# Second attention's row maxima: from a TensorE transpose and a ScalarE copy to a transposing DMA, with wider copies and rewritten engine orders

## The chip, the cores and the metric

One core of a Trainium2 chip runs the whole program. The metric is device time in microseconds of one execution; the profile gives the span from the first to the last instruction, and the start and duration of each instruction on each engine: PE (TensorE), PEld (its weight loads), ACT (ScalarE), DVE (VectorE), POOL (GpSimd) and SP (SyncE, which here only issues DMAs).

## What is computed

Two layers over x of shape (8, 256, 128): each a cross attention with 16 heads and then a mixture of experts. The change lies in the second layer's attention, whose core is:

```python
# latents x and context ctx, 256 rows each per batch; head width 64, 16 heads
q = rmsnorm(layernorm(x) @ Wq)                            # per head
k, v = rmsnorm(kv_in @ Wk), kv_in @ Wv                    # kv_in: 256 ctx rows and 256 latent rows
scores = q @ k.T * 64 ** -0.5                             # 256 x 512 for each head
probs = softmax(where(mask, scores, -inf))                # the maximum of each row is subtracted first
x = x + (probs @ v) @ Wout + bout
```

## The kernel before

The program runs five stages one behind the other. The fourth, `attend_layer1`, stands between 435 and 915 us of the span. Its work is cut into 16 units: 8 batches times two halves of 8 heads. A unit has four pairs of heads, and 6 tiles of 128 rows (four of k, two of q). Products are made from f16 high and low halves: q and k go to "stacked" tiles (`q_stack`, `k_stack`: high and low on 128 partitions), and the high half is also kept by itself in `q_high`, `k_high`, with extra rows for the mask and for the row's negative maximum.

Each engine works through a list of events written out by hand: `CYCLE` holds one turn's order, `OPENING` the start. An event is a name and a number; `<` means that it belongs to the next unit, `<<` to the one after that, `>` to the one before. `program` (L1312) unrolls them. The events that matter here:

- `k`, `q`, `v`: projections on PE (three matmuls, L1580 to 1582), and what ACT and DVE do with them. `nw`, `norm`, `hi`, `low` on POOL (some `hi` on ACT): the norm of a tile and its split in high and low, into `natural`.
- `turn` (SP, L1467): a transposing DMA of one tile of `natural` (128x1024 f16) into a stack. `copy` (SP, L1479, L1481): a DMA that copies the stack's high half into `k_high` or `q_high`, one tile at a time, six a unit. `mask`: two small loads.
- `r` (16 a unit): PE multiplies q_high and k_high for 128 rows (`rows`, L1619), DVE takes the negative maximum of each row into `neg_max` (L1883). The first `r` of a unit waits for all six copies.
- `m` (4 a unit, one per pair of heads): PE transposes `neg_max` (128x4, f32) into a PSUM bank (L1605), ACT copies it to `neg_rows` as f16 (L1765), SP places those rows in `q_high` (L1490). So the score matmul subtracts the maximum by itself.
- `s` (16): PE's score matmuls (L1639, L1640, four a group). The first of a pair waits for the pair's placed maxima (`max_in`). `h`, `f`: ACT's exponentials. `L` (DVE) and `P` (POOL): their low halves. `w` (8): PE weighs the values. `n` (DVE), `a` (PE, ACT): divide and transpose. `o`: output projection (L1682).

The events k, q, v, o, m and a share two PSUM banks (`MISC`). All DMAs of the stage are issued by SP, in its order; a wait there holds all that stands behind it.

Of the kernel before, what the change touches and what calls it, by code (L numbers as in the profile page):

```python
# [667 lines left out]
def experts_layer0(nc, io, keep):  # L668


    with ExitStack() as ctx:
# [1924 lines left out]
```

## Time and profile before

| | |
|---|---|
| median of three runs | 1052.38 us (1045.96 to 1055.06) |
| profiled execution, its own time | 1056.8 us |
| its span | 1055.0 us |
| mean granted TensorE clock | 0.929 of 2.4 GHz |
| PE, DVE, ACT, POOL busy, share of the span | 85, 74, 70, 62% |
| second attention | about 435 to 915 us |

A share of busy time is an average over stages with different limits, so the stage's own windows are read below. Matmuls are pipelined: the duration of one is longer than the distance to the next, and what one occupies is read from the starts.

### The profile page before, as it was taken

The numbers are of one execution on the slowest core, as the hardware profiler recorded it, in microseconds if no ns is written. First come the engines' busy times: TensorE is split into PE (matmuls) and PEld (weight loads), VectorE is DVE, ScalarE is ACT, GpSimd is POOL, SyncE is SP. The second block draws the span as 40 slices with busy tenths as digits, with TensorE's granted clock in tenths as the row PEclk, the third lists the DMA queues.
The fourth block names the chain that finished last, engine by engine and source line by source line (L and its number), as shares of the span: only waits on it lengthen the run. The fifth ranks groups of instructions, "written<-read, shape, count | busy, mean of one in ns | idle before, by whom it ended". The sixth has DMA issues, their size and how long they took to land. (4 is left out here: it accounts for less than half of the span.)

```text
span 1055.0 us, 25389 instructions
## 1 busy us (share of the span) xinstructions
PE 894.6 (85%) x8803; PEld 580.0 (55%) x8803; DVE 784.4 (74%) x1785; ACT 733.9 (70%) x1523; POOL 651.1 (62%) x650
## 2 busy tenths in 40 slices
PE   2779998845799998469999999999999989689986
PEld 1346666632444444116777777677777766544565
DVE  7857886655766667789889898889989976467541
ACT  2257778858855555569999999899999976461132
POOL 4134454433277887359889888888998872211525
PEclk9889999976799999679999999999999998779888
DMA  7402111022000000064555555655555650150250
GB/s 275 99 2 32 19 16 16 1 61 111 9 23 22 22 23 1 1 119 85 90 85 91 82 90 92 91 92 92 91 93 91 92 86 8 39 237 1 73 140 25
DMA packets 177615, 71.66 MB, mean 68 GB/s; under 512 B 156536, under 2 KB 174439, under 8 KB 176686
## 3 DMA queue, kind: packets, MB, share of 16 engines
q1 hardware_dynamic: 176072, 67.49, 32.1%
q0 software_dynamic: 1440, 2.82, 0.7%
q8 instruction: 61, 1.00, 0.4%
q14 instruction: 42, 0.34, 0.1%
HBM read 26.44 MB, written 8.77 MB: 33 GB/s over the span
## 5 line engine op out<-in xcount | busy, mean ns | idle before, releaser
L1883 DVE TENSOR_REDUCE e_neg_max<-e_row_scores 128x1 f32<-128x512 f32 x256 | 167.1, 683 | 32.2 <-PE e_row_scores L1619 31.6
L1561 POOL TENSOR_TENSOR e_p_lo<-e_probs,e_p_hi 128x1024 f16<-128x1024 f32 x64 | 136.1, 2127 | 66.4 <-ACT e_p_hi L1786 37.2
L1786 ACT ACTIVATE e_p_hi<-e_scores 128x512 f16<-128x512 f32 x256 | 145.7, 598 | 1.7 <-PE e_scores L1640 1.5
L406 POOL TENSOR_TENSOR b_p_lo<-b_probs,b_p_hi 128x512 f16<-128x512 f32 x64 | 73.9, 1154 | 96.9 <-ACT b_probs L557 96.0
L1639 PE MATMUL e_scores<-e_q_stack,e_k_stack 128*128 128x256 f16 x512 | 122.5, 273 | 3.2 <-DVE e_p_lo L1890 2.0
L1640 PE MATMUL e_scores<-e_q_high,e_k_high 128*128 128x256 f16 x512 | 122.1, 272 | 0.0
L800 POOL TENSOR_TENSOR c_h_lo<-c_hidden,c_h_hi 128x512 f16<-128x512 f32 x68 | 78.6, 1156 | 52.7 <-ACT c_h_hi L1008 51.4
L1661 PE MATMUL e_mix<-e_v_cols,e_p_hi 128*128 128x65 f16 x1024 | 108.2, 193 | 2.4 <-DVE e_attended L1902 1.4
L1662 PE MATMUL e_mix<-e_v_cols,e_p_hi 128*128 128x64 f16 x1024 | 108.4, 196 | 0.0
L1663 PE MATMUL e_mix<-e_v_cols,e_p_lo 128*128 128x65 f16 x1024 | 107.9, 192 | 0.0
L1619 PE MATMUL e_row_scores<-e_k_high,e_q_high 65*128 65x512 f16 x256 | 87.0, 387 | 20.1 <-DMA e_q_high<-e_q_stack 19.4
L1556 POOL TENSOR_TENSOR e_natural<-e_raw,e_natural 128x512 f16<-128x512 f32 x90 | 102.5, 1160 | 0.6 <-ACT e_natural L1735 0.6
L1661 PEld LDWEIGHTS e_mix<-e_v_cols,e_p_hi 128*128 128x128 f16 x1024 | 95.9, 96 | 10.9 <-issue 2.5
L1662 PEld LDWEIGHTS e_mix<-e_v_cols,e_p_hi 128*128 128x128 f16 x1024 | 95.6, 97 | 7.9 <-issue 0.6
L1663 PEld LDWEIGHTS e_mix<-e_v_cols,e_p_lo 128*128 128x128 f16 x1024 | 95.8, 100 | 0.0
L1890 DVE TENSOR_TENSOR e_p_lo<-e_scores,e_p_hi 128x512 f16<-128x512 f32 x128 | 85.7, 682 | 12.1 <-ACT e_scores L1793 12.1
L589 DVE TENSOR_REDUCE b_neg_max<-b_row_scores 128x2 f32<-128x512 f32 x128 | 82.5, 684 | 15.5 <-PE b_row_scores L423 13.2
L1535 POOL TENSOR_TENSOR e_raw<-e_raw,e_inv 128x512 f32<-128x512 f32 x90 | 91.9, 1042 | 1.2
L554 ACT ACTIVATE b_p_hi<-b_scores 128x1024 f16<-128x1024 f32 x64 | 65.7, 1027 | 35.9 <-PE b_scores L443 34.0
L1057 ACT ACTIVATE c_gated<-c_gate_ps 128x512 f32<-128x512 f32 x64 | 38.2, 597 | 64.6 <-PE c_gate_ps L848 64.6
L1143 DVE TENSOR_TENSOR c_upped<-c_up_ps,c_gated 128x512 f32<-128x512 f32 x64 | 44.3, 691 | 46.6 <-PE c_up_ps L848 46.6
L1798 ACT ACTIVATE e_probs<-e_scores 128x512 f32<-128x512 f32 x128 | 76.4, 602 | 1.5 <-PE e_scores L1640 1.5
(398 smaller groups left out, 2693.2 us busy)
## 6 DMA issues: line engine op xcount, KB each, us to landing
e_k_high<-e_k_stack SPq DMA_DIRECT2D x64, 128.0 KB
e_q_high<-e_q_stack SPq DMA_DIRECT2D x32, 128.0 KB
w<-in_w SPq DMA_DIRECT2D x2, 2048.0 KB, 10.3
c_w<-in_w SPq DMA_DIRECT2D x17, 192.0 KB, 2.4
placed_scratch<-in_no_rows SPq DMA_DIRECT2D x1, 2313.0 KB, 18.8
a_mask_q<-in_mask_q SPq DMA_DIRECT2D x4, 512.0 KB, 7.9
a_mask_k<-in_mask_k SPq DMA_DIRECT2D x1, 2048.0 KB, 14.0
parts_scratch<-a_parts SPq DMA_DIRECT2D x8, 256.0 KB, 2.3
```

The costliest lines, as they stand in the source:

```text
L1535: nc.gpsimd.tensor_tensor(raw[par][:, j], raw[par][:, j], bc(inv[:, HU * j:HU * j + HU], (P, HU, D1), 2), ALU.mult).then_inc(normed, 1)
L1556: nc.gpsimd.tensor_tensor(natural[:, j, :, at], raw[u % 2][:, j], natural[:, j, :, hi], ALU.subtract).then_inc(low_done, 1)
L1561: nc.gpsimd.tensor_tensor(p_lo[q % 2][1][:], probs[:], p_hi[q % 2][1][:], ALU.subtract).then_inc(lo_done[1], 1)
L1619: pe.matmul(row_scores[n % RBANKS][:], q_high[par][0:MASK1 + 1, h, P * qt:P * qt + P], k_high[par][0:MASK1 + 1, h, :], start=True, stop=Tr ...
L1639: pe.matmul(out, k_stack[par][:, h, cols], q_stack[par][:, h, :], start=(kt % 2 == 0), stop=False, skip_group_check=True)
L1640: mm = pe.matmul(out, k_high[par][:, h, cols], q_high[par][:, h, :], start=False, stop=True, skip_group_check=True)
L1661: pe.matmul(out, p_hi[buf][head][:, kt, at], values[:, 0:D1 + 1], start=first, stop=False, skip_group_check=True)
L1662: pe.matmul(out[:, 0:D1], p_hi[buf][head][:, kt, at], values[:, D1 + 1:2 * D1 + 1], start=False, stop=False, skip_group_check=True)
L1663: mm = pe.matmul(out, p_lo[buf][head][:, kt, at], values[:, 0:D1 + 1], start=False, stop=last, skip_group_check=True)
L1786: act.activation(p_hi[q % 2][head][:, at, :], bank[:], ACT.Exp).then_inc(exp_done, 1)
L1883: dve.tensor_reduce(neg_max[q % 2][:, i % 4:i % 4 + 1], row_scores[n % RBANKS][:], AX.X, ALU.max, negate=True).then_inc(max_done, 1)
L1890: dve.tensor_tensor(p_lo[q % 2][0][:, at, :], scores[n % SBANKS][:], p_hi[q % 2][0][:, at, :], ALU.subtract).then_inc(lo_done[0], 1)
```

## The change

The transposes of the maxima leave PE, and the copies of them leave ACT. `neg_max` becomes a 128x128 f16 tile of which four columns are written, cleared once at the start. A new SP event `mt` transposes it by DMA into `max_t`; `m` then waits for that and places its first four rows. The copies of the high halves take two tiles at a time: three a unit. `m` no longer uses the shared PSUM banks. All orders are rewritten for this, and a third table, `CLOSING`, gives the last two units an order of their own.

```diff
 CYCLE = {
     "PE": (
-        "r8 k1<< w5> r9 s0 m1 s1 k2<< r10 r11 k3<< w6> s2 w7> m2 q0<< q1<< s3 s4 w0 s5 a2> r12 r13 a3> s6 v0< o0> r14 s7 "
-        "r15 v1< w1 s8 s9 s10 m3 r0< r1< a0 v2< r2< w2 v3< r3< s11 s12 w3 r4< s13 m0< k0<<< r5< r6< s14 a1 s15 w4 r7<"
+        "r8 s0 r9 s1 s2 r10 k1<< k2<< r11 w5> s3 k3<< r12 r13 q0<< s4 w6> w7> s5 q1<< a2> r14 r15 s6 s7 w0 a3> w1 s8 s9 "
+        "a0 s10 v0< w2 o0> s11 r0< r1< v1< r2< r3< v2< s12 w3 r4< s13 s14 r5< a1 v3< s15 r6< r7< k0<<< w4"
     "ACT": (
-        "k1<< f15> m1 h0 h1 f0 k2<< k3<< f1 m2 f2 q0<< h2 q1<< h3 f3 h4 a2> f4 a3> ln0<< ln1<< ln2<< h5 v0< f5 h6 f6 "
-        "hi0<< f7 v1< h7 h8 h9 m3 f8 f9 a0 v2< hi1<< f10 h10 v3< f11 h11 h12 f12 m0< h13 k0<<< f13 h14 h15 a1 f14"
+        "f15> h0 h1 f0 f1 k1<< k2<< h2 h3 f2 k3<< q0<< h4 f3 f4 h5 q1<< f5 h6 h7 f6 f7 a2> a3> h8 ln0<< ln1<< a0 ln2<< h9 "
+        "f8 f9 v0< f10 h10 h11 hi0<< hi1<< f11 v1< v2< h12 f12 h13 h14 f13 a1 f14 v3< h15 k0<<<"
     "DVE": (
-        "r8 r9 k1<< n2> r10 r11 L0 k2<< k3<< L1 n3> q0<< gain0<< gain1<< q1<< clamp0<< L2 r12 r13 v0< L3 r14 o0> r15 n0 "
-        "v1< r0< r1< L4 L5 r2< r3< v2< v3< r4< n1 L6 r5< r6< k0<<< r7< L7"
+        "k0<< r9 r10 L0 L1 r11 n2> k1<< k2<< r12 r13 k3<< gain0<< n3> L2 q0<< gain1<< L3 q1<< n0 clamp0<< r14 r15 L4 L5 "
+        "v0< o0> r0< r1< r2< r3< v1< v2< n1 L6 r4< r5< L7 r6< r7< v3< r8<"
     "POOL": (
-        "low0< hi2< hi3< P2> low1< low2< low3< hi4< P3> norm5< hi5< low4< low5< P0 nw0<< norm0<< norm1<< norm2<< norm3<< "
-        "P1 norm4<<"
+        "P2> hi2< low1< norm4< hi3< low2< low3< hi4< P3> norm5< low4< hi5< low5< P0 P1 nw0<< norm0<< norm1<< norm2<< "
+        "norm3<< low0<<"
     "SP": (
-        "turn0< turn1< mask0< m1 turn2< turn3< copy0< copy1< turn4< turn5< m2 copy2< copy3< copy4< copy5< m3 m0<"
+        "turn0< mt1 turn1< turn2< m1 turn3< mt2 turn4< turn5< m2 copy0< mask0< copy1< copy2< mt3 m3 mt0< m0<"
...
 OPENING = {
...
     "SP": (
-        "mask0.0 turn0.0 turn1.0 turn2.0 turn3.0 copy0.0 copy1.0 turn4.0 turn5.0 copy2.0 copy3.0 copy4.0 copy5.0 turn0.1 "
-        "turn1.1 m0.0 copy0.1 copy1.1 turn2.1 turn3.1 m1.0 m2.0 turn4.1 turn5.1 mask0.1 copy2.1 copy3.1 copy4.1 copy5.1 "
-        "m3.0 m0.1"
+        "turn0.0 turn1.0 turn2.0 turn3.0 turn4.0 turn5.0 mask0.0 copy0.0 copy1.0 copy2.0 turn0.1 turn1.1 mask0.1 mt0.0 "
+        "turn2.1 turn3.1 m0.0 mt1.0 turn4.1 turn5.1 m1.0 mt2.0 copy0.1 copy1.1 copy2.1 m2.0 mt3.0 m3.0 mt0.1 m0.1"
...
+CLOSING = {
...
+        "a3.13 r14.14 r15.14 s7.14 w0.14 w1.14 s8.14 s9.14 s10.14 a0.14 o0.13 v1.15 r0.15 r1.15 w2.14 r2.15 r3.15 w3.14 "
...
+        "turn0.15 turn1.15 mt1.14 turn2.15 turn3.15 m1.14 mt2.14 turn4.15 turn5.15 m2.14 copy0.15 copy1.15 copy2.15 "
+        "mask0.15 mt3.14 m3.14 mt0.15 m0.15 mt1.15 m1.15 mt2.15 m2.15 mt3.15 m3.15"
...
-MISC = ("k", "q", "v", "o", "m", "a")
+MISC = ("k", "q", "v", "o", "a")
...
-        neg_max = [sb(f"neg_max{i}", [P, 2 * QT], F32) for i in range(2)]
-        neg_rows = [sb(f"neg_rows{i}", [2 * QT, P], F16) for i in range(2)]
+        neg_max = [sb(f"neg_max{i}", [P, P], F16) for i in range(2)]
+        max_t = [sb(f"max_t{i}", [P, P], F16) for i in range(2)]
...
-            def copy_high(u, j):
+            def copy_high(u, i):
...
-                sp.wait_ge(turned[j % 2], turned_at(u, j))
-                if u and j == 0:
+                for j in (2 * i, 2 * i + 1):
+                    sp.wait_ge(turned[j % 2], turned_at(u, j))
+                if u and i == 0:
...
-                t = j if j < KT else j - KT
-                cols = slice(P * t, P * t + P)
-                if j < KT:
+                if i < PLACES:
+                    cols = slice(2 * P * i, 2 * P * i + 2 * P)
                     dma = sp.dma_start(k_high[par][0:D1, :, cols], k_stack[par][0:D1, :, cols])
                 else:
-                    dma = sp.dma_start(q_high[par][0:D1, :, cols], q_stack[par][D1:P, :, cols])
+                    dma = sp.dma_start(q_high[par][0:D1], q_stack[par][D1:P])
...
-                use = uses[("m", p, q // PU)]
-                sp.wait_ge(misc_taken[use.bank], use.after)
-                sp.dma_start(row, neg_rows[q % 2][:]).then_inc(max_in[q % 2], 16)
+                sp.wait_ge(max_in[q % 2], 32 * (q // 2) + 16)
+                sp.dma_start(row, max_t[q % 2][0:2 * QT, :]).then_inc(max_in[q % 2], 16)
+
+            def turn_max(q):
+
+                sp.wait_ge(max_done, 4 * (q + 1))
+                if q >= 2:
+                    sp.wait_ge(max_in[q % 2], 32 * (q // 2))
+                sp.dma_start_transpose(max_t[q % 2][:], neg_max[q % 2][:]).then_inc(max_in[q % 2], 16)
...
-            def turn_max(q):
-                bank, ready = emptied(("m", q % PU, q // PU))
-                pe.wait_ge(max_done, 4 * (q + 1))
-                pe.transpose(bank[0:2 * QT, 0:P], neg_max[q % 2][:], ident32[:]).then_inc(ready, 1)
...
-                    pe.wait_ge(high_in, 64 + 16 * 6 * (u + 1))
+                    pe.wait_ge(high_in, 64 + 16 * 3 * (u + 1))
...
-                    pe.wait_ge(max_in[q % 2], 16 * (q // 2 + 1))
+                    pe.wait_ge(max_in[q % 2], 32 * (q // 2 + 1))
...
-            def take_max(q):
...
-                act.copy(neg_rows[q % 2][:], bank[0:2 * QT, 0:P]).then_inc(taken, 1)
...
+                dve.memset(neg_max[par][:].bitcast(F32), 0.0).then_inc(cleared, 1)
...
-                    use = uses[("m", (q - 2) % PU, (q - 2) // PU)]
-                    dve.wait_ge(misc_ready[use.bank], use.ready)
+                    dve.wait_ge(max_in[q % 2], 32 * (q // 2))
```

## Rows read from the trace of the kernel before

**Rows 1.** Busy us (x instructions) by stretch, two of 13 units, all 13 summed; last: PEclk, DMA share, GB/s.
```profile
662.56:692.56 30.00, 27.84 (x332) 20.36 (x331) 24.90 (x48) 26.38 (x60) 24.46 (x24) 0.94 0.58 81
...
801.55:827.52 25.97, 25.15 (x324) 18.86 (x322) 23.67 (x46) 25.12 (x58) 23.67 (x23) 1.00 0.53 93
...
sum 356.95, PE 341.21 PEld 255.88 DVE 320.11 ACT 338.37 POOL 316.43; mean PE 26.25 PEld 19.68 DVE 24.62 ACT 26.03 POOL 24.34
```
**Rows 2.** TensorE's timeline: start us, us, operation [idle before <-releaser]; matmuls overlap.
```profile
600.06 0.38 PE L1619 MATMUL e_row_scores<-e_k_high,e_q_high 65*128 65x512 f16 x1
...
600.72 0.27 PE L1639 MATMUL e_scores<-e_q_stack,e_k_stack 128*128 128x256 f16 x1
...
601.16 0.19 PE L1661 MATMUL e_mix<-e_v_cols,e_p_hi 128*128 128x65 f16 x1
...
601.90 0.38 PE L1619 MATMUL e_row_scores<-e_k_high,e_q_high 65*128 65x512 f16 x1
...
602.56 0.27 PE L1605 MATMUL e_misc<-ident,e_neg_max 128*4 128x128 f32 x1
602.66 0.38 PE L1580 MATMUL e_misc<-wkv_hi,ctx_hi 128*128 128x512 f16 x1
...
603.31 0.60 PE L1619 MATMUL e_row_scores<-e_k_high,e_q_high 65*128 65x512 f16 x2
...
651.94 0.60 PE L1619 MATMUL e_row_scores<-e_k_high,e_q_high 65*128 65x512 f16 x2 [1.40 <-DMA e_q_high<-e_q_stack]
...
871.90 1.03 PE L1619 MATMUL e_row_scores<-e_k_high,e_q_high 65*128 65x512 f16 x2 [3.34 <-DMA e_q_high<-e_q_stack]
...
892.96 2.02 PE L1682 MATMUL e_misc<-wout,nrm 128*128 128x128 f32 x16 [0.40 <-ACT nrm L1774]
894.82 0.38 PE L1619 MATMUL e_row_scores<-e_k_high,e_q_high 65*128 65x512 f16 x1
```
**Rows 3.** Waits of TensorE, 497 to 855 us: total us, times, longest.
```profile
PE e_row_scores L1619 <- DMA e_q_high<-e_q_stack: 15.1, 12, 2.2
```
**Rows 4.** ScalarE's timeline around one copy of maxima.
```profile
639.83 0.25 ACT L1765 CAST e_neg_rows<-e_misc 4x128 f16<-4x128 f32 x1
639.99 0.58 ACT L1798 ACTIVATE e_probs<-e_scores 128x512 f32<-128x512 f32 x1
```
**Rows 5.** SP's timeline: the first place of maxima; q turns and q copies of one unit.
```profile
471.15 0.66 SPq L1490 DMA_DIRECT2D e_q_high<-e_neg_rows  x1
...
641.78 3.86 SPq L1467 DMA_TRANSPOSE e_q_stack<-e_natural  x2
...
647.79 1.46 SPq L1481 DMA_DIRECT2D e_q_high<-e_q_stack  x2
```
**Rows 6.** The page: DMA packets of the whole span.
```profile
DMA packets 177615, 71.66 MB, mean 68 GB/s; under 512 B 156536, under 2 KB 174439, under 8 KB 176686
```
**Rows 7.** Line L1467 (issue min/median/max ns; landing), then L366's landing (first attention's rows).
```profile
L1467 SPq DMA_TRANSPOSE e_k_stack<-e_natural x64: 1232/1254/2317, 450.5 to 857.9; - x64
DMA to landing us min/median/max: 3.0/3.6/5.5
...
DMA to landing us min/median/max: 1.6/1.7/1.8
```
**Rows 8.** Line L1490 (issue min/median/max ns), and SP's waits, 497 to 855 us.
```profile
L1490 SPq DMA_DIRECT2D e_q_high<-e_neg_rows x64: 572/634/1270, 471.2 to 898.4; - x64
...
SPq L1490 <- ACT e_neg_rows L1765: 113.8, 26, 9.0
```
**Rows 9.** GpSimd's waits, 497 to 855 us, and two lows of unit 1 in its timeline.
```profile
POOL e_p_lo L1561 <- ACT e_probs L1798: 18.7, 25, 1.3
POOL e_p_lo L1561 <- ACT e_p_hi L1786: 16.6, 12, 3.7
...
471.97 2.27 POOL L1556 TENSOR_TENSOR e_natural<-e_raw,e_natural 128x512 f16<-128x512 f32 x2
```
**Rows 10.** Busy us by stretch (PE, PEld, DVE, ACT, POOL; PEclk, DMA share, GB/s), 870 to 880 us.
```profile
870.00:880.00 10.00, 8.10 (x70) 5.07 (x71) 5.05 (x8) 3.83 (x8) 0.14 (x1) 0.66 0.13 22
```

More of the change, by code:

```diff
@@ L1273 @@
     "PE": (
[4 rows of a table removed]
[4 rows of a table added]
     ),
     "ACT": (
[5 rows of a table removed]
[4 rows of a table added]
     ),
     "DVE": (
[5 rows of a table removed]
[5 rows of a table added]
     ),
     "POOL": (
-        "nw0.0 bias0.0 bias1.0 bias2.0 bias3.0 nw0.1 norm0.1 norm1.1 norm2.1 low0.1 low1.1 norm3.1 hi2.1 hi3.1 norm4.1 "
-        "low2.1 low3.1 hi4.1 norm5.1 hi5.1 low4.1 low5.1 P0.0 nw0.2 norm0.2 norm1.2 P1.0 norm2.2 norm3.2 norm4.2"
+        "bias0.0 bias1.0 nw0.0 bias2.0 bias3.0 nw0.1 norm0.1 norm1.1 norm2.1 low0.1 low1.1 norm3.1 hi2.1 hi3.1 low2.1 "
+        "low3.1 norm4.1 hi4.1 norm5.1 hi5.1 low4.1 low5.1 nw0.2 norm0.2 norm1.2 norm2.2 P0.0 norm3.2 P1.0 low0.2"
     ),
     "SP": (
-        "mask0.0 turn0.0 turn1.0 turn2.0 turn3.0 copy0.0 copy1.0 turn4.0 turn5.0 copy2.0 copy3.0 copy4.0 copy5.0 turn0.1 "
-        "turn1.1 m0.0 copy0.1 copy1.1 turn2.1 turn3.1 m1.0 m2.0 turn4.1 turn5.1 mask0.1 copy2.1 copy3.1 copy4.1 copy5.1 "
-        "m3.0 m0.1"
+        "turn0.0 turn1.0 turn2.0 turn3.0 turn4.0 turn5.0 mask0.0 copy0.0 copy1.0 copy2.0 turn0.1 turn1.1 mask0.1 mt0.0 "
+        "turn2.1 turn3.1 m0.0 mt1.0 turn4.1 turn5.1 m1.0 mt2.0 copy0.1 copy1.1 copy2.1 m2.0 mt3.0 m3.0 mt0.1 m0.1"
+    ),
+}
+CLOSING = {
[7 rows of a table added]
+    ),
+    "ACT": (
[5 rows of a table added]
+    ),
+    "DVE": (
[4 rows of a table added]
+    ),
+    "POOL": (
+        "low1.15 P2.13 norm4.15 hi2.15 hi3.15 low2.15 low3.15 hi4.15 P3.13 norm5.15 low4.15 hi5.15 low5.15 P0.14 P1.14 "
+        "P2.14 P3.14 P0.15 P1.15 P2.15 P3.15"
+    ),
+    "SP": (
+        "turn0.15 turn1.15 mt1.14 turn2.15 turn3.15 m1.14 mt2.14 turn4.15 turn5.15 m2.14 copy0.15 copy1.15 copy2.15 "
+        "mask0.15 mt3.14 m3.14 mt0.15 m0.15 mt1.15 m1.15 mt2.15 m2.15 mt3.15 m3.15"
     ),
@@ L1312, in program, with listed @@
 def program(engine):
-    first = []
-    for text in OPENING.get(engine, "").split():
-        event, unit = text.split(".")
-        first.append(word(event)[:2] + (int(unit),))
+    def listed(table):
+        events = (text.split(".") for text in table.get(engine, "").split())
+        return [word(event)[:2] + (int(unit),) for event, unit in events]
+    first = listed(OPENING)
     cycle = [word(text) for text in CYCLE[engine].split()]
-    out, seen = list(first), set(first)
+    last = listed(CLOSING)
+    out, seen = list(first), set(first + last)
     for turn in range(min(lag for _, _, lag in cycle), UNITS + max(lag for _, _, lag in cycle)):
@@ L1329, in program @@
             out.append((name, i, u))
-    return out
-MISC = ("k", "q", "v", "o", "m", "a")
+    return out + last
+MISC = ("k", "q", "v", "o", "a")
 Use = namedtuple("Use", "bank ready before after")
@@ L1440, in _ @@
         def _(sp):
-            sp.wait_ge(cleared, 6)
+            sp.wait_ge(cleared, 8)
             for par in range(2):
@@ L1500, in _ @@
                     place_max(PU * u + i)
+                elif name == "mt":
+                    turn_max(PU * u + i)
         @block.gpsimd
@@ L1691, in _ @@
                     rows(u, i)
-                elif name == "m":
-                    turn_max(PU * u + i)
                 elif name == "s":
@@ L1757, in take_values @@
                 act.copy(v_cols[u % 2][:, t, :, 0:D1], heads(bank)).then_inc(v_high, 1)
-            def take_max(q):
-                bank, taken = filled(("m", q % PU, q // PU))
-                if q >= 2:
-                    act.wait_ge(max_in[q % 2], 16 * (q // 2))
-                act.copy(neg_rows[q % 2][:], bank[0:2 * QT, 0:P]).then_inc(taken, 1)
             def take_attended(u, i):
@@ L1807, in _ @@
                     high(u, i)
-                elif name == "m":
-                    take_max(PU * u + i)
                 elif name == "a":
@@ L1856, in low_values @@
                 if u == 0 and t == 0:
-                    dve.wait_ge(cleared, 6)
+                    dve.wait_ge(cleared, 8)
                 dve.wait_ge(v_high, KT * u + t + 1)
```

42 rows, old and new, of tables (CLOSING, OPENING) are left out of this document.

## The prediction

> **What bounds the kernel now.** The page's busy shares are averages over five stages and name no limit, so I read the stage that changes. Its table by units is the view to keep: 13 equal units of the second attention, from one mask load to the next, take 356.95 / 13 = 27.46 us each, and in one TensorE is busy 26.25, ScalarE 26.03, VectorE 24.62 and GpSimd 24.34 us [rows 1]. All four are nearly full. Busy is a union of overlapping durations, so I take what an operation occupies from the starts in TensorE's timeline [rows 2]: a score group 601.16 - 600.72 = 0.44 us, a row-maximum matmul (600.72 - 600.06) - 0.44 = 0.22, a weighing 601.90 - 601.16 = 0.74, a transpose of maxima 602.66 - 602.56 = 0.10, a projection 603.31 - 602.66 = 0.65, an output projection 894.82 - 892.96 = 1.86; for a pair of transposes of attended rows I take two of the kind above, 0.20. One unit has 16, 16, 8, 4, 10, 1 and 4 of these: 7.04 + 3.52 + 5.92 + 0.40 + 6.50 + 1.86 + 0.80 = 26.04 us.
>
> The list of waits gives the rest: in the same units TensorE stands 15.1 us before the first row-maximum matmul of a unit, for the copies of the high halves [rows 3]. That is 1.16 us a unit, and 26.04 + 1.16 = 27.20 of 27.46. So TensorE's own work and this one wait set the period; ScalarE comes second. Long waits may also cost clock: the longest was 2.2 us, and one unit, of 30.00 us, had a granted clock of 0.94 of 2.4 GHz, so part of it ran at 1.2 GHz [rows 1, 3].
>
> **The change part by part.** *Work taken away.* TensorE loses four transposes a unit: 0.40 us. ScalarE loses four copies; the next instruction started 639.99 - 639.83 = 0.16 us after one [rows 4], so 0.64 us a unit. ScalarE is then at 26.03 - 0.64 = 25.39 and TensorE at 26.04 - 0.40 = 25.64: TensorE is the floor, and ScalarE's saving is worth nothing by itself, but leaves room for a tighter order. VectorE only writes its maxima as f16, not f32; I cost that at nothing, under its 27.46 - 24.62 = 2.8 us of cover, which 16 reduces would use up if each grew by 0.18 us. The two added clears stand before the stage's work.
>
> *The copies.* Before, six a unit, about 0.7 us of SP's queue each (1.46 for two); now three. In one unit SP issued the two q turns, a place of maxima and four copies from 641.78 to 647.79 + 1.46 = 649.25, and the row matmul that needs them started at 651.94: 2.7 us behind the last issue [rows 2, 5]. In the new order all three copies come behind turn 5, with m2 ahead of them and two mask loads between: 641.78 + 3.86 + 6 x about 0.63 (the small issue's price [rows 8]) = 649.4, against 649.25. So the queue gains nothing there. Two other things move. r0 of the next unit comes later on TensorE: s11, w2 and a0 now stand ahead of it, v1 behind it, and three transposes of maxima are gone: 0.44 + 0.74 + 0.20 - 0.65 - 0.30 = +0.43 us. And the k copies consist of pieces of 512 bytes instead of 256, the q copy of 4 KB rows; today 156,536 of the program's 177,615 packets are under 512 bytes [rows 6]. If the bytes land at the old pace, the wait keeps 1.16 - 0.43 + 0.15 = 0.9 us; if the new pieces halve the 2.7 us, it goes altogether. I take the middle, 0.45 left: 0.7 us a unit gained. By the Trainium skill (DMA: Bandwidth & Descriptors, Specifications) 512 bytes is the least size for line rate, which no run here shows yet; by it the wait would go and the unit gain 1.16.
>
> *The new path of the maxima.* Before: a transpose on TensorE (0.27 us), a copy on ScalarE (0.25), one small transfer. Now: a transposing transfer of 128x128, a wait of SP for its landing, and the small transfer, all on SP's queue. No row shows a transposing transfer of this size. From below, the first attention's small transfer of such rows: 1.7 us from issue to landing; from above, the turns, eight such blocks each: 3.6 us median, 5.5 the longest [rows 7]. By size it is nearest the small one, by kind the turn; I take 2.3. A pair's chain is then about 1.3 (the fourth reduce behind its matmul: one reduce queued ahead, and itself) + 2.3 + 1.7 + 0.2 = 5.5 us. For pair 0 the cover is what TensorE does from r3 to the next turn's s0: v2, s12, w3, r4, s13, s14, r5, a1, v3, s15, r6, r7, k0, w4, r8 = 3 x 0.65 + 4 x 0.44 + 2 x 0.74 + 5 x 0.22 + 0.20 = 6.5 us. It fits with 1 us to spare; at 3.6 us it is 0.3 too long. Pair 1's last maximum comes at the end of a turn, and s4 stands behind s0 to s3, r9 to r13, k1 to k3, q0 and w5: 1.76 + 1.10 + 2.60 + 0.74 = 6.2 us; but m1 is queued behind turn 2, which waits for GpSimd's low2. Behind the waiting m3 stand mt0, m0 and turn 0 of the next unit; behind m1 stand turns 3 to 5, and so the copies. I put 0.1 us a unit for what sticks out.
>
> *SP's queue.* Today a unit takes 4 x 1.25 + 3.9 for the turns, 6 x 0.7 for copies and 6 x 0.63 for masks and places: 16.9 us; SP also stands 113.8 / 13 = 8.8 us waiting for ScalarE's rows [rows 5, 7, 8]. After: three copies less (-2.1), four transposing issues more, each between 0.63 and 1.25 (+2.5 to 5.0): 17.3 to 19.8, and two landings waited out in full (1.7 to 3.6 each): 20.7 to 27.0. It fills a period near 26 only at its upper end.
>
> *GpSimd* works 24.34 us a unit and waits (18.7 + 16.6) / 13 = 2.7 us for ScalarE [rows 1, 9]. To reach 25.64 its new order (P1 ahead of the norms, low0 last) has to give back 1.4 us of that; if none, it is the limit at 27.0.
>
> *The end and the start.* Before 871.90 TensorE stands 3.3 us for the last copies, and the clock is 0.66 from 870 to 880: two thirds of it at 1.2 GHz, some 3.4 us of work lost [rows 2, 10]. CLOSING keeps r0 of unit 15 behind the copies, so I take 2 of these 6.7. At the start the first place of maxima went out at 471.15 [rows 5]; now m0.0 stands behind turn3.1, which needs GpSimd's low3.1, done at 471.97 + 2.27 = 474.2 [rows 9]: up to 3.4 us later with SP's issue, against three copies less ahead of r0.0. I take +1.
>
> *Sum.* 0.40 + 0.7 - 0.1 = 1.0 us a unit, over 14 units -14; the end -2; the start +1: -15 on the profiled execution's own 1056.8, or 1042. That execution lies 4.4 above the median of the runs (1052.4); from the median the sum gives 1037. I predict 1039, between the two.
>
> **The rivals.**
> *A: the wait for the copies stays.* For it: the last copy is issued 0.15 us later than now, and GpSimd's last low, which starts this chain, has norm4, hi2 and hi3 between P2 and itself that stood ahead of P2. Then 0.40 us a unit count: 14 x 0.4 = 6, so 1046 from the median. Against it: r0's later place.
> *B: the maxima come late, and the kernel is slower.* SP's queue is in order, and the transposing transfer shares DMA engines that are busy 0.53 to 0.58 [rows 1] with turns and copies. At the turns' longest landing, 5.5 us, the chain to s0 is 8.7 us against a cover of 6.5: 2.2 us a unit, 1.1 more than the 0.40 + 0.7 gained: 14 x 1.1 = +15, less the end, 1066; with pair 1 caught too, 1080 and more. It decides from a landing of about 4.4 us on. Against it: half the turns land within 3.6 us with eight times the bytes. The Trainium skill (VectorE: DVE Perf Modes, The three transpose paths, and its rules) leans to this side: TensorE for 128x128 where PSUM will do, 390 ns against 1309 by DMA; no run here shows the second figure.
> *C: the wait goes wholly and the units run at their floor*, 25.64 us; one unit already took 25.97 [rows 1]. 14 x 1.82 = 25 and 4 at the end: 1023. The waits of GpSimd and ScalarE would have to fall in step.
>
> **How the numbers follow.** Forecast (1030 to 1043, its own range) 0.43; A 0.27; B 0.17; C 0.13. About 1% (10 us) is what a measurement of this kernel can tell from no change: its three runs lie 9 us apart. Faster by over 1% (below 1041.9): most of the forecast and C, 0.50; within: the rest of the forecast, and A, 0.33; slower: B, 0.17. The range 1023 to 1062 reaches to C's time and into the lower part of B, and leaves some 2 in 10 outside.
>
> **What would show it.** Right: units of 26.2 to 26.6 us; TensorE's wait for the copies at 0.5 us a unit or less; transposing transfers of the maxima landing in 2 to 3 us; score matmuls hardly waiting for placed maxima. Wrong: score matmuls waiting over 1 us a unit for the small transfer (B); row matmuls still waiting 1 us for the copies (A); GpSimd without waits and the unit at 27 (its order gives nothing back).

## The result, and the profile after

The changed kernel takes 1057.30 us (median of 20 runs, 1053.23 to 1061.66) against 1053.61 us for the kernel before on the same chip: ratio 1.0043, interval 1.0026 to 1.006. I had forecast 1039. The expected 15 us did not come; it is 0.4% slower. The time does lie inside the range that I had stated, 1023 to 1062, but that reached so far up only for rival B, which is not what happened: luck, not a hit. The profiled execution took 1053.89 us, 3.4 under its median.

Two lines of its page, the span and the packets [rows 6]:

```profile
span 1051.7 us, 25184 instructions
...
DMA packets 155342, 73.75 MB, mean 70 GB/s; under 512 B 116856, under 2 KB 151143, under 8 KB 154414
```

Its units, from mask to mask, two of 12 and the sum (columns as in [rows 1]):

```profile
620.69:650.03 29.34, 26.00 (x319) 18.69 (x315) 24.20 (x48) 25.72 (x55) 24.26 (x23) 1.00 0.50 87
650.03:677.19 27.16, 26.53 (x342) 19.48 (x339) 24.53 (x48) 25.81 (x57) 24.25 (x23) 1.00 0.48 94
...
sum 331.16, PE 316.27 PEld 229.03 DVE 293.93 ACT 310.36 POOL 290.57; mean PE 26.36 PEld 19.09 DVE 24.49 ACT 25.86 POOL 24.21
```

331.16 / 12 = 27.60 us a unit, against 27.46 [rows 1]. TensorE's list of waits in these 12 units (511 to 843 us) answers to [rows 3]:

```profile
PE e_row_scores L1655 <- DMA e_q_high<-e_q_stack: 6.9, 8, 2.0
PE e_scores L1675 <- DMA e_q_high<-e_max_t: 4.9, 10, 0.8
PE e_row_scores L1655 <- DVE e_neg_max L1907: 2.5, 12, 0.2
```

The wait for copies fell from 1.16 to 6.9 / 12 = 0.58 us a unit, but two new waits stand beside it: for placed maxima (0.41) and for the reductions (0.21). Wait by wait, the 0.58 us gained at the copies are lost again at the other two (0.62). Where the loop closes is seen on SP. The lines of the new transfer and of the turns (issue ns and landing, as in [rows 7]):

```profile
L1528 SPq DMA_TRANSPOSE e_max_t<-e_neg_max x64: 1095/1178/2464, 469.7 to 893.7; - x64
...
L1499 SPq DMA_TRANSPOSE e_k_stack<-e_natural x64: 1232/1262/2263, 448.9 to 863.6; - x64
...
DMA to landing us min/median/max: 3.0/3.2/4.9
```

A transposing transfer of one 128x128 tile holds SP for 1.18 us, nearly as long as a turn with eight times the bytes (1.26). SP's timeline of one unit, whose first row matmul (r0) started at 656.56 us; `mt` is L1528, `m` L1521, turns L1499, copies L1511 and L1513, masks L1486:

```profile
659.50 2.36 SPq L1528 DMA_TRANSPOSE e_max_t<-e_neg_max  x1
662.97 0.62 SPq L1521 DMA_DIRECT2D e_q_high<-e_max_t  x1
663.70 1.26 SPq L1499 DMA_TRANSPOSE e_k_stack<-e_natural  x1
665.05 1.19 SPq L1528 DMA_TRANSPOSE e_max_t<-e_neg_max  x1
666.35 2.62 SPq L1499 DMA_TRANSPOSE e_k_stack<-e_natural  x2
669.02 0.59 SPq L1521 DMA_DIRECT2D e_q_high<-e_max_t  x1
669.71 1.24 SPq L1499 DMA_TRANSPOSE e_k_stack<-e_natural  x1
671.05 1.19 SPq L1528 DMA_TRANSPOSE e_max_t<-e_neg_max  x1
672.34 3.38 SPq L1499 DMA_TRANSPOSE e_q_stack<-e_natural  x2
675.76 0.58 SPq L1521 DMA_DIRECT2D e_q_high<-e_max_t  x1
676.45 0.68 SPq L1511 DMA_DIRECT2D e_k_high<-e_k_stack  x1
677.19 1.74 SPq L1486 DMA_DIRECT2D e_k_high<-mask_scratch  x2
679.03 0.68 SPq L1511 DMA_DIRECT2D e_k_high<-e_k_stack  x1
679.81 0.58 SPq L1513 DMA_DIRECT2D e_q_high<-e_q_stack  x1
```

The next r0, from TensorE's timeline:

```profile
684.05 0.60 PE L1655 MATMUL e_row_scores<-e_k_high,e_q_high 65*128 65x512 f16 x2 [1.00 <-DMA e_q_high<-e_q_stack]
```

From 663.70 to 680.39 SP issues with hardly a gap, and 3.66 us later r0 starts. A unit of the kernel before (a second profiled execution, r0 at 651.59 and 679.71) looks the same, with other items:

```profile
658.00 0.63 SPq L1490 DMA_DIRECT2D e_q_high<-e_neg_rows  x1
659.51 2.64 SPq L1467 DMA_TRANSPOSE e_k_stack<-e_natural  x2
...
672.51 0.66 SPq L1490 DMA_DIRECT2D e_q_high<-e_neg_rows  x1
673.22 2.58 SPq L1479 DMA_DIRECT2D e_k_high<-e_k_stack  x2
675.85 1.33 SPq L1481 DMA_DIRECT2D e_q_high<-e_q_stack  x2
```

So the period looks like a closed chain. r0 of a unit leads to the last scores (s15) of the unit before it on TensorE and to the maxima on VectorE; s15 frees the k stack for turn0, the maxima free `mt`; SP then works through its list to the last copy, and that copy's landing frees the next r0. SP stands idle too, but at the other end: between the last copy and turn0, where nothing of the next unit may start.

The links can be read one by one in units 4 to 13. In the kernel before, turn0 starts 0.07 us behind the end of s15, and r0 starts 0.05 us behind the landing of the last copy (the last mark on the semaphore that the copies raise), both in all ten units. In the changed kernel r0 starts 0.05 us behind that landing in nine of ten, mt1 0.03 us behind the reduction of r7 in nine, and turn0 0.07 or 0.08 us behind s15 in eight.

Means over units 4 to 12, each start in us after the unit's own r0, worked out from SP's and TensorE's timelines (the kernels are those of the experiments below):

```
                         m0     turn0   mt1    turn2   last copy   next r0
                                                        issued
before                   6.60    8.10    -     12.94    24.61      27.51
changed                  5.50    6.83   8.49   11.27    24.05      27.61
a_free (no mt)           2.94    6.67    -     10.33    23.33      26.98
a_s14                    5.49    6.32   8.65   11.52    24.49      28.06
a_t1                     5.38    6.94   9.86   11.30    24.22      27.85
a_early                  6.70    5.26   8.95   10.32    23.48      27.33
b_wide                   6.46    7.92    -     12.81    23.51      26.85
b_s14                    6.46    7.28    -     12.49    23.13      26.61
```

Against before, turn0 goes out 1.27 us earlier. From turn0 to the last copy SP needs 17.2 us instead of 16.5: mt1 and mt2 add 1.2 us each, the masks 0.5 (1.67 against 1.20), and the three copies fewer take off 2.1. From the end of the last issue to r0 it takes 3.6 us instead of 2.9. What turn0 gained is spent before r0.

The stage in parts, from TensorE's starts, two executions of each kernel (before; changed): from its first projection to s0 of unit 2, 90.0 and 89.3; 91.7 and 91.5. Eleven units from there, 302.2 and 302.4; 303.2 and 305.6. From s0 of unit 13 to the end, 87.9 and 85.1; 81.9 and 82.8. So +1.9, +2.1 and -4.2 us: in these four the stage takes 478.4 us either way. Both profiled executions of before (1056.80 and 1056.16) lie some 3 us above that kernel's median, so the +3.7 us between the medians cannot be placed by them.

### The profile page after: what moved, and what is told of

Its sections match the earlier page's. It is cut to its first block and busy times, and to the rows that moved or that the text cites. A ratio compares the mean times of both kernels' runs of the same rounds, so it can differ in the third digit from the quotient of the medians.

```text
span 1051.7 us, 25184 instructions
## 1 busy us (share of the span) xinstructions
PE 894.7 (85%) x8739; PEld 569.0 (54%) x8739; DVE 780.1 (74%) x1787; ACT 729.5 (69%) x1459; POOL 649.4 (62%) x650
## 5 line engine op out<-in xcount | busy, mean ns | idle before, releaser
L1907 DVE TENSOR_REDUCE e_neg_max<-e_row_scores 128x1 f16<-128x512 f32 x256 | 164.3, 684 | 23.0 <-PE e_row_scores L1655 20.3
L1812 ACT ACTIVATE e_p_hi<-e_scores 128x512 f16<-128x512 f32 x256 | 154.5, 651 | 20.7 <-PE e_scores L1676 17.5
L1698 PE MATMUL e_mix<-e_v_cols,e_p_hi 128*128 128x64 f16 x1024 | 106.0, 195 | 0.0
L1697 PE MATMUL e_mix<-e_v_cols,e_p_hi 128*128 128x65 f16 x1024 | 105.8, 192 | 0.1
L1699 PE MATMUL e_mix<-e_v_cols,e_p_lo 128*128 128x65 f16 x1024 | 105.5, 191 | 0.0
L1824 ACT ACTIVATE e_probs<-e_scores 128x512 f32<-128x512 f32 x128 | 81.9, 668 | 0.2
```

Source lines behind the costliest of these rows:

```text
L1697: pe.matmul(out, p_hi[buf][head][:, kt, at], values[:, 0:D1 + 1], start=first, stop=False, skip_group_check=True)
L1698: pe.matmul(out[:, 0:D1], p_hi[buf][head][:, kt, at], values[:, D1 + 1:2 * D1 + 1], start=False, stop=False, skip_group_check=True)
L1699: mm = pe.matmul(out, p_lo[buf][head][:, kt, at], values[:, 0:D1 + 1], start=False, stop=last, skip_group_check=True)
L1812: act.activation(p_hi[q % 2][head][:, at, :], bank[:], ACT.Exp).then_inc(exp_done, 1)
L1907: dve.tensor_reduce(neg_max[q % 2][:, i % 4:i % 4 + 1], row_scores[n % RBANKS][:], AX.X, ALU.max, negate=True).then_inc(max_done, 1)
```

## The experiments

Names beginning with a start from the changed kernel, with b from the kernel before. Ratios are to the kernel before on the same chip. A period is taken from s0 of unit 2 to s0 of unit 13, divided by 11; a wait "from the starts" is what the distance between two starts has over its shortest.

**The parts alone.** Two-tile copies only:

```diff
-"... turn2< turn3< copy0< copy1< turn4< turn5< m2 copy2< copy3< copy4< copy5< m3 m0<"
+"... turn2< turn3< copy0< turn4< turn5< m2 copy1< copy2< m3 m0<"
```

> The kernel before with the two-tile copies alone: three copies a unit, the first behind turn 3, the other two behind m2, the orders of all other engines as before and the maxima by TensorE and ScalarE. Theory (in the changed kernel wide copies save issues, and what lengthened the stretch from the last turn to r0 from 6.8 to 8.2 us is where the copies stand): with the first copy ahead of turns 4 and 5 the last copy is issued some 1.2 us earlier than before (two issues of 0.6 us fewer behind m2), the wait for copies goes from 1.36 to about 0.6 us a unit, 14 x 0.7 = 10 us: 1043 us, ratio 0.990. Rival (pieces of 512 bytes do not land faster, and the last 256 KB copy brings twice the bytes behind the last issue): the wait stays at 1.2 to 1.5 us a unit, the time within 3 us of 1053.6, ratio 1.000.

1050.54 us, ratio 0.9958 (0.9932 to 0.9984). The period in its profile is 26.87 us, r0's wait 0.90 against 1.36 to 1.43 from the starts in the two profiles of before. Faster, but less than half of what the theory gave. Its profiled execution (span 1041.3) lies some 7 us under its median, so the ratio says more than the period. The last copy is issued 1.1 us earlier and lands later: 3.34 us to r0 against 2.90.

The transposing transfer only, old orders, six copies:

```diff
-"turn0< turn1< mask0< m1 turn2< turn3< copy0< copy1< turn4< turn5< m2 copy2< ... m3 m0<"
+"turn0< mt1 turn1< mask0< m1 turn2< turn3< copy0< copy1< mt2 turn4< turn5< m2 copy2< ... mt3 m3 mt0< m0<"
```

> The kernel before with the transposing transfer alone: maxima by a transfer on SyncE (mt ahead of m, at the old places of m), six copies a unit, the order of all engines as before with TensorE's and ScalarE's steps of the maxima taken out. Theory (TensorE gives back 0.40 us a unit, but each mt costs SyncE 1.1 to 1.2 us, and behind m2 and the mt2 in front of turn 4 the copies are later): copies are issued 1 to 2 us later, r0 waits 2 to 3 us a unit instead of 1.36, the scores wait 0.5 us: slower than before, 1060 to 1075 us. Rival 1 (the issues of mt are covered as the forecast had it): minus 0.40 a unit, 1048 us. Rival 2 (the waits take just what TensorE gives back): 1053 us.

1110.54 us, ratio 1.0504 (1.0471 to 1.0538): slower by 56 us, where at most 21 were expected. TensorE's waits, 497 to 855 us:

```profile
PE e_row_scores L1627 <- DMA e_q_high<-e_q_stack: 28.3, 11, 3.2
PE e_scores L1647 <- DMA e_q_high<-e_max_t: 12.4, 11, 2.5
```

Period 31.06 us. The theory's direction is right (copies and maxima both late), its size was too small.

Both parts, old orders:

> The changed kernel's two paths (two-tile copies and the transposing transfer) in the orders of the kernel before. With the two runs of either part alone (copies alone: period 26.86 us, ratio 0.9958; transfer alone: 31.09 us, ratio 1.050) and the changed kernel this fills the square. Theory (the costs add on SyncE's queue: the transfer lengthens it, the copies shorten it): from 31.09 the copies take 0.6 to 1.8 us, period 29.3 to 30.5 us, 1085 to 1102 us, ratio 1.03 to 1.045; the orders made for it then gave back 2 to 3 us a unit. Rival (copies and transfer are independent of each other's place and the orders do little): the square adds up to what the changed kernel has, 1057 to 1065 us.

1093.10 us, ratio 1.0413 (1.036 to 1.0465), period 29.83. This is inside the theory's range. The orders written for the change thus take back 3.7% (1.0413 to 1.0043); without them the change would be a loss of 4%.

**What the transfer costs.** Left out, and doubled:

```diff
# a_free: m waits for the maxima, places a constant
-                sp.dma_start_transpose(max_t[q % 2][:], neg_max[q % 2][:]).then_inc(max_in[q % 2], 16)
# a_twice: one more, into a tile that nobody reads, ahead of it
+                sp.dma_start_transpose(spare[q % 2][:], neg_max[q % 2][:]).then_inc(max_in[q % 2], 16)
```

> The changed kernel without its transposing transfers: the maxima are still found, and the placing transfer m still waits for them, but places a constant (-8) in their stead, so this part of the computation is left out. Everything else stands as in the changed kernel. It gives the whole price of the transfer, issue, landing and what waits behind it. Theory (SyncE's queue sets the loop): the wait at r0 falls from 0.80 to under 0.2 us, those of s4, s8 and s12 (0.64 us together) to nothing, r2 and r3 keep 0.47 us: period 25.4 + 0.6 = 26.0 us, 14 x 1.55 = 22 us less: 1035 us, ratio 0.982. Rival (the loop through ScalarE and GpSimd or the reductions hold the period): 27.0 us or more, over 1049 us.

1042.90 us, ratio 0.9921 (0.9885 to 0.9957), period 26.96. The transfer's whole price in the changed kernel is 1.0043 - 0.9921 = 1.2%, some 13 us, not 22; the period stops at the rival's 27.0, not at the theory's 26.0. SP's waits in it, 497 to 855 us:

```profile
SPq L1498 <- PE e_scores L1673: 39.8, 13, 3.1
SPq L1499 <- POOL e_natural L1594: 37.8, 41, 3.0
```

Without the transfer SP stands 3.1 us a unit for s15 ahead of turn0, and 2.9 for GpSimd's tiles between the turns. Four transfers a unit, 4.8 us of issue, fill that idle time first; only the rest shows.

> The changed kernel with each transposing transfer issued twice, first into a spare tile that nobody reads: four more issues of about 1.2 us a unit on SyncE. Theory (the issue time on SyncE stands in the chain from the maxima of r4 to r7 over the turns to the copies, two of the four within it): copies land 2.4 us later and the maxima 1.2 us later, the period grows by 2.4 to 3.6 us, 14 x that: 1091 to 1108 us, ratio 1.035 to 1.05. Rival (SyncE has slack, and only the landing of the transfer counts): the second lands some 1 us later, period + 0.5 us or less, at most 1065 us.

1104.93 us, ratio 1.0504 (1.0449 to 1.056), period 31.34: 3.8 us more for four more issues of about 1.2, a little over the theory's 3.6; 3.0 of it lie between turn0 and the last copy. The first set cost 0.6 us a unit, the second 3.8, as if SP's slack in the chain was used up by then. `m` waits for both landings here, so issue and landing are not told apart.

**What the chain is made of.** Three exchanges in the changed kernel:

```diff
# a_r3, TensorE
-r0< r1< v1< r2< r3< v2< s12
+r0< r1< v1< r2< v2< r3< s12
# a_mask, SP
-m1 turn3< mt2 turn4< turn5< m2 copy0< mask0< copy1< copy2<
+m1 mask0< turn3< mt2 turn4< turn5< m2 copy0< copy1< copy2<
# a_copy0, SP
-turn3< mt2 turn4< turn5< m2 copy0< mask0< copy1< copy2<
+turn3< mt2 copy0< turn4< turn5< m2 mask0< copy1< copy2<
```

> The changed kernel with one pair of TensorE's steps exchanged: the second values projection v2 now stands before the fourth row-scores tile r3, not behind it, so that the maximum of r1 has 1.3 us more before its bank is wanted again. Theory (the new order of the steps costs 0.47 us a unit by itself: in the changed kernel's trace r2 and r3 wait 0.09 + 0.38 us in the mean of units 3 to 12 for VectorE's reductions): the wait in front of r3 goes below 0.1 us, and 14 units bring 14 x 0.35 = 5 us: 1052 us, ratio to the kernel before 0.999. Rival (the loop is set elsewhere, by the copies or by GpSimd and ScalarE, and a wait taken away here comes back at r0 or at the scores): r3's wait is gone, but the period stays at 27.60 us and the time at 1057 us, ratio 1.0035.

1060.44 us, ratio 1.0051 (1.0029 to 1.0073). From the starts, r3's wait went from 0.38 to 0.07 us, and 0.29 at a1 and 0.13 at r7 came in its place. The rival: a wait taken off TensorE comes back elsewhere.

> The changed kernel with SyncE's mask step (two issues, 1.62 us at unit 7) moved from between the copies to the place between m1 and turn3, where SyncE waits for a landing anyway. Theory (the copies' wait at r0, 0.80 us a unit in the changed kernel, is what SyncE's queue sets behind turn 5: m2, copy0, mask, copy1, copy2): copy1 and copy2 are issued 1.6 us earlier, the wait at r0 falls to under 0.3 us, 14 x 0.5 = 7 us: 1050 us, ratio 0.997. Rival 1 (the landing of 768 KB behind turn 5 sets it, not the issues): r0 waits 0.6 to 0.8 us as before, the time stays within 2 us of 1057. Rival 2: turn3 is late by the mask's issues, turn 4 and 5 with it, and r0 waits longer: over 1060 us.

1067.29 us, ratio 1.0105 (1.0068 to 1.0143). r0's wait did fall, from 0.80 to 0.44, but by the list of waits (511 to 843 us) placed maxima now cost 1.6 us a unit:

```profile
PE e_scores L1675 <- DMA e_q_high<-e_max_t: 19.5, 17, 2.5
PE e_row_scores L1655 <- DMA e_q_high<-e_q_stack: 3.7, 6, 1.0
```

The time is the second rival's, but not its reason, since r0 waits less. m2 stands behind the mask now, at 20.74 us after r0 instead of 19.28. A second chain runs over it: m2, its landing, s8, s15, the next turn0. Here it is the one that binds: by the starts s8 now waits 1.6 us.

> The changed kernel with the first copy (256 KB of k) issued ahead of turns 4 and 5 instead of behind m2. Theory (the wait at r0, 0.80 us, comes from 768 KB and four issues behind turn 5; with the copies alone in the old orders, where the first copy stands there, it was 0.90 with the stretch from turn 5 shorter): turns 4 and 5 go out 0.7 us later, but one copy less stands behind them; r0's wait goes to 0.4 to 0.6 us, 14 x 0.3 = 4 us: 1053 us, ratio 1.000. Rival 1 (only the end of SyncE's chain counts, and the sum of its issues is the same): r0 waits 0.7 to 0.9 us, 1057 us, ratio 1.004. Rival 2 (m2, now 0.7 us later, is what the scores wait for, as with the mask moved): s8's wait goes from 0.26 to about 1 us, 1065 us.

1072.11 us, ratio 1.0185 (1.0145 to 1.0224). The second rival, and more: r0's wait is nearly gone, s8's is 1.85 us by the starts. One copy, 0.7 us of issue, ahead of m2 put m2 1.6 us later (20.92), since turn 4 took longer as well. Period 29.04.

```profile
PE e_scores L1675 <- DMA e_q_high<-e_max_t: 23.1, 16, 2.7
PE e_row_scores L1655 <- DVE e_neg_max L1907: 2.5, 12, 0.2
PE e_row_scores L1655 <- DMA e_q_high<-e_q_stack: 1.2, 3, 0.6
```

> The changed kernel itself once more, for a second profiled execution: the first was one of its fastest (1053.89 us, 3.4 under its median). Theory (what the executions differ by lies in the unit loop's waits for copies and placed maxima): a time near 1057 shows a period of 27.8 to 28.0 us, with the sum of TensorE's waits 0.2 to 0.4 us a unit over the 2.20 of the first. Rival (they differ outside this stage, in other stages' clock): the period is 27.6 us again, and the rest of the program is longer.

1057.21 us: period 27.78, TensorE's waits 2.37 us a unit against 2.20. Just under the theory's numbers, but in its sense: of the 3.3 us between the two executions 2.4 lie in the eleven units.

> The kernel before once more, for a second profiled execution: the first, 1056.8 us, was 3.2 us over its median of 1053.6. Theory (what executions differ by lies in the waits of the unit loop): a time near 1053 shows a period of 27.2 to 27.3 us and a wait at r0 of 1.1 to 1.2 us instead of 27.47 and 1.36. Rival (it lies in the other stages): 27.4 to 27.5 us again.

1056.16 us: again above the median, with 27.49 us a unit and 1.43 at r0. So it could not tell the two apart.

**The gates of the chain.** turn0 and turn1 overwrite columns that only the even scores of a head read, so they may go after s14:

```diff
# a_s14, and b_s14 on top of b_wide
-                    sp.wait_ge(scored, 16 * (u - 1))
+                    sp.wait_ge(scored, 16 * (u - 1) - (j < PLACES))
# a_t1: SP's order alone
-turn0< mt1 turn1< turn2< m1
+turn0< turn1< mt1 turn2< m1
# a_early: the loosened wait, and
-"turn0< mt1 turn1< turn2< m1 ... mt3 m3 mt0< m0<"
+"turn1< mt1 turn2< m1 ... mt3 m3 mt0< turn0<< m0<"
```

> The changed kernel with one wait of SyncE loosened: the turns of the first two k tiles (turn0, turn1) wait for the scores s14 of the unit before, whose columns they overwrite, instead of s15. Theory (the unit period is a closed chain: s15 releases turn0, from there SyncE issues back to back, turn0 6.8 us after r0, over mt1, turn1 to turn5, mt2, m1, m2, copies and mask to the last copy at 24.0 us, 3.6 us more to the next r0; whatever SyncE saves or adds in this chain is the period's): turn0 goes out at the end of m0, 0.6 to 0.7 us earlier, period down by 0.5 to 0.7 us, 14 x 0.6 = 8 us: 1049 us, ratio 0.996 to 0.998. Rival (turn0 is bound by GpSimd's tiles or mt1 by the reductions of r7, 0.4 us behind): the 0.7 us come back as a wait at mt1 or turn1: 1055 to 1057 us, ratio 1.003.

1059.35 us, ratio 1.0047 (1.0019 to 1.0076): nothing gained. SP's waits, 511 to 843 us:

```profile
SPq L1528 <- DVE e_neg_max L1907: 49.7, 32, 2.3
...
SPq L1498 <- PE e_scores L1676: 0.9, 1, 0.9
```

The wait for s15 is nearly gone (0.9 us, against 8.1 in the changed kernel), and the wait of `mt` for the reductions rose from 38.7 to 49.7. turn0 came 0.5 us earlier, mt1 did not.

> The changed kernel with one exchange on SyncE: turn1 ahead of mt1. With the loosened wait alone turn0 came 0.5 us earlier after r0 (6.32 against 6.83), but mt1 still stood until the reduction of r7, 8.65 us after r0, with turns 1 to 5 and the copies behind it, and nothing was gained. Theory (the gate of the chain is mt1's wait for the maxima of r4 to r7): turn1 follows turn0 at 8.2 us, mt1 comes at 9.6 us without waiting, turn2 at 10.9 instead of 11.3, and all behind it 0.4 us earlier: period down by 0.3 to 0.5 us, 14 x 0.4 = 6 us: 1052 us, ratio 0.997 to 1.000. Rival 1 (m1 is now 1.1 us nearer to its transfer's issue and waits for the landing, so that turn 3 is where it was): 1056 to 1058 us, ratio 1.004. Rival 2 (the scores s4 wait for m1, over 0.8 us): slower, over 1060 us.

1058.26 us, ratio 1.004 (1.0013 to 1.0066): nothing either. mt1 no longer waits (a gap of 0.10 us ahead of it), but turn0 stands for s15, and turn2 is issued at 11.30 us as before. The first rival has the time and turn 3's place (13.47 us after r0, 13.51 in the changed kernel), but not the reason: m1 waits only 0.19 us. The 0.3 us of idle time taken away ahead of mt1 came back as 0.1 us of a later turn0 and 0.2 us of longer issues of turn1 and mt1; why these got longer, no run shows.

> As the run with the loosened wait, and SyncE's order changed where its chain stands idle: turn0 between mt0 and m0 (so that the 1.13 us in which m0 waits for the landing of its transfer are used), and turn1 ahead of mt1. Theory (closed chain through SyncE): turn2 is issued at 9.7 instead of 11.3 us after r0, the chain gets 1.5 to 1.8 us shorter, until the next bound, 26.9 us, which the run without the transfer showed: period 26.9 to 27.1 us, 14 x 0.6 to 0.7 = 9 us: 1048 us, ratio 0.994 to 0.998; the wait at r0 under 0.5 us. Rival 1 (the second chain, m2 to s8 to s15 to turn0, is as long and has its own price): s4 and s8 wait over 0.7 us together and the time is 1054 us or more. Rival 2 (turn0 waits for GpSimd's low part or for s14 behind mt0, and m0 stands behind it): s4's wait grows over 1 us, 1065 us or more.

1051.63 us, ratio 0.9975 (0.9947 to 1.0004), period 27.25: 0.7% under the changed kernel. Here both gates are out of the way, turn2 goes at 10.32, the last copy 0.6 us earlier. This fits two gates, 0.4 us apart: s15 ahead of turn0, and the reduction of r7 ahead of mt1, of which taking either alone brings nothing. But this run does a third thing as well: turn0 now fills the 1.1 us in which SP waited for m0's transfer. That the two gates alone would have been enough is not shown. The period did not reach the 27.1 of the theory.

> The kernel before with the two-tile copies alone, and the same wait loosened (turn0 and turn1 wait for s14 instead of s15). Theory (the same closed chain is there in the kernel before: m0 6.5 us after r0, turn0 at 7.9 with 0.85 us of idle time ahead of it for s15, then back to back to the last copy): turn0 0.6 to 0.8 us earlier, period from 26.9 by 0.3 to 0.7 us down towards TensorE's own 25.9: 14 x 0.4 = 6 us under the 1050.5 of the run with the copies alone: 1045 us, ratio 0.988 to 0.992: faster than both kernels. Rival (GpSimd's tiles are next by less than 0.2 us): 1049 to 1051 us, ratio 0.995.

1043.32 us, ratio 0.9885 (0.983 to 0.994), period 26.55. This beats both kernels. turn0 goes out 0.64 us earlier than in b_wide, and here some of it arrives: turn2 0.32 us earlier, the last copy 0.38, r0 0.24. The rest meets a second gate in the old orders too: m1 now waits 0.40 us (0.08 in b_wide) and starts 0.02 or 0.03 us behind ScalarE's copy of its maxima in six of nine units. The lead over b_wide is less sure than the one over the two kernels: the two intervals touch, and the profiled execution (1037.24 us) lies 6 us under its median.

**The old path in the new orders, and the end.** Where two of the steps `m` stand on TensorE, in the first try (a_old, -) and in the second (a_old2, +):

```diff
-... s3 k3<< m2 r12 r13 q0<< s4 w6> w7> s5 ... w1 m3 s8 s9 a0 ...
+... s3 k3<< r12 r13 q0<< s4 w6> w7> m2 s5 ... w1 s8 s9 m3 a0 ...
```

> The changed kernel with the old path of the maxima put back: its orders of all engines and its two-tile copies stay, the transposing transfers are gone, and TensorE's transpose and ScalarE's row copy of each maximum stand again in the orders (m0 to m3 a unit). Theory (SyncE's queue is what the transposing transfers made long: four issues of 1.1 to 1.25 us a unit and 3.2 us of waits for their landings ahead of m): SyncE gets 8 us a unit back, the copies stand some 3 us earlier, the wait at r0 falls from 0.80 to about 0.1 us and the scores' waits (0.64 us) go; TensorE has 0.45 us more work; r2 and r3 keep their 0.47 us. Period 25.9 + 0.6 = 26.5 us against 27.60, 14 x 1.1 = 15 us: 1042 us, ratio 0.988. Rival (the new orders themselves are what costs, TensorE's bunched steps and ScalarE's loop with four row copies more): the period stays at 27.4 or above, 1054 us or more, ratio 1.000 or above.

1123.87 us, ratio 1.0689 (1.0644 to 1.0734). My places for m were bad, and the run says nothing on the orders. TensorE's waits, 497 to 855 us:

```profile
PE e_misc L1637 <- DVE e_neg_max L1915: 24.4, 11, 2.2
PE e_misc L1612 <- ACT e_squares L1759: 17.1, 11, 1.6
```

> The old path of the maxima in the changed kernel's orders once more, with the steps m2 and m3 set later (m2 behind w7, m3 behind s9): in the first try TensorE stood 2.38 us a unit at m3 for the reductions and 1.72 us at q0 for a bank that m2 had held, which is the place of m and not the orders. Two-tile copies, the opening of the kernel before, the changed kernel's list for the end. Theory (the new orders are sound, only the transfer is dear): waits at m and q0 under 0.3 us, period 26.5 to 26.9 us, the end as with the list: 1040 to 1046 us, ratio 0.987 to 0.993. Rival (the new orders leave no room for the old path: its steps share two banks with five others, and TensorE goes through its steps in order): another wait of 1 us or more a unit appears, period over 27.5 us, 1055 us or more.

1076.87 us, ratio 1.0244 (1.0211 to 1.0277). The rival: still 1.51 us a unit at m3, period 29.12. What the new orders would give to the old path stays open.

> The kernel before with the two-tile copies (as in the run with the copies alone, ratio 0.9958) and with the changed kernel's list of steps for the end of the stage (CLOSING: units 14 and 15), the old path of the maxima kept, its steps m set into that list. Theory (the list for the end is worth 6 to 8 us by itself: from the first row-scores tile of unit 15 to the end of the stage it is 34.0, 34.0, 34.0 and 35.5 us in four kernels that have the list and 43.3, 41.2, 41.5 and 40.9 us in four that have not): 41.2 goes to 35 us, 1050.5 - 6 = 1044.5 us, ratio 0.990: faster than both kernels. Rival (the m steps in the list wait as they did in the run with the old path in the new orders, 38.8 us, or what the list saves is lost in unit 14): 1049 us or more, ratio 0.995 or above.

1049.54 us, ratio 0.9973 (0.9948 to 0.9998). The rival: from r0 of unit 15 to the end it did fall, from 41.2 to 35.1 us, but unit 14 took 33.8 instead of 26.7. I had compared by r0, and the list only puts that r0 later. From s0 of unit 13 to the end it is 85.4 with the list and 84.8 without.

## Why the prediction was wrong, point by point

- **TensorE's saving, 0.40 us a unit: right.** Period less waits, from the starts, gives 27.47 - 1.64 = 25.83 before and 27.56 - 2.20 = 25.36 after: 0.47, give or take 0.1.
- **The wait for copies, 1.16 to 0.45: nearly right in size** (0.58 by the same list), **but by luck.** The copies did not come sooner: r0 follows the last r0 after 27.61 us instead of 27.51. TensorE came later, held by the new waits. By the landing marks the last copy, twice as large, lands 3.2 us behind its issue in b_wide and 3.5 in the changed kernel, against 2.8. The Trainium skill (DMA: Bandwidth & Descriptors, Specifications) has 512 bytes as the least size for line rate. The trace does not bear that out for these copies: a 256-byte packet took 25 ns and one of 512 bytes 45, a tenth less per byte; one of 4 KB (the new q copy) took 227, at 1.8 times the pace. So the k copies gained next to nothing by their wider pieces.
- **The landing, 2.3 us: right for three of the four.** mt0 to m0, which waits for nothing else, takes 2.56 us with the issue. By the landing marks mt0, mt1 and mt2 take 2.4 to 2.8 us, and mt3, behind the copies, 3.8. Rival B's point of 4.4 us was not reached in the mean.
- **"0.1 us a unit for what sticks out": mis-sized.** Placed maxima cost 0.41 us by the list and 0.64 from the starts (s4, s8, s12). And a term was missing: r2 and r3 follow r0 and r1 so closely that they wait for the reductions, 0.47 us from the starts. Put together from the starts, a unit got -0.47 (work), -0.56 (r0, 1.36 to 0.80), +0.64 and +0.47: +0.1 us, where my sum had -1.0.
- **The step that failed is the premise of the sum**, "TensorE's own work and this one wait set the period". A wait that ends last shows who released TensorE, not what a saving of TensorE's work would be worth. The chain over SP sets the period, in both kernels: a_r3 took 0.3 us of waiting off TensorE and it came back, a_twice, a_mask and a_copy0 lengthened or reordered SP's list alone and cost 3.8, 1.5 and 1.5 us a unit, b_s14 opened its first gate and gained.
- **SP's queue, 20.7 to 27.0 us that "fills a period near 26 only at its upper end": failed with it.** I compared a sum of issues with the whole period. What counts is the stretch from turn0, which may not go before s15, to r0: 19.4 us before and 20.8 after, with little idle time in it. I had even named what stands behind m1 ("turns 3 to 5, and so the copies"), and put it with all else at 0.1 us; mt1, whose wait I did not follow, stands ahead of turns 1 and 2 as well.
- **GpSimd** gave nothing back: 37.3 us of waits in 13 units are 2.9 a unit, against 2.7. I had put the limit at 27.0 then. a_free stands at 26.96, which fits; that GpSimd sets it was not tried.
- **Start +1, end -2**: +1.9 and -4.2. Of the rivals none was it. A had the wait at r0 stay; B had the landing slow. The time lies between A and B by another way.
- **The other side's rule**: the Trainium skill (VectorE: DVE Perf Modes, Rules for kernel authors) prefers TensorE for a 128x128 transpose where PSUM will do. The runs agree: with TensorE's saving counted in, the transfer cost 5% in the old orders; in orders made for it leaving it out gains 1.2%; and the best kernel here keeps the transpose on TensorE.

## What to carry to other kernels

Before costing a saving on the busiest engine, follow one period round: what releases the first item in the queue that feeds it, what that queue issues from there on, and what its last landing releases. If that closes on itself, only what shortens one of its links counts, and a queue can be full in it while half a dozen microseconds of idle time stand at its other end. Look there first for an instruction that waits for a late result ahead of work that could go; and where taking away one wait brings nothing, look for a second gate just behind it before dropping the theory.

## What the runs showed of the hardware that I had not expected

A transposing transfer's issue hardly differed between the two sizes here: 1.18 us on SP for 32 KB, 1.26 us for 256 KB, against 0.61 for the small placing transfer that follows. Two-tile copies cost the same issue time as one-tile copies (0.68 us, against about 0.65 to 0.7 before), so halving their number halves SP's part of them, but the last one's landing took 0.4 us longer (b_wide).
